# DeepFM-style recommender on one core: when ScalarE copies, and four instead of three matmuls in the last steps

## Chip, cores and metric

One core of a Trainium2 chip. The metric is the device time of one execution in microseconds (us), lower is better. The kernel before takes 350.41 us, the median of three runs (350.3 to 350.61).

## What is computed

A batch of 1024 rows, 26 sparse fields, 16-wide embeddings. Each field's index fetches one row of 26 x 16 numbers (its embedding for every field's table), so that a sample has an array `A` of 26 x 26 x 16 = 10816 numbers.

```python
X = X_sparse + offsets
fm1 = jnp.sum(fm1_emb[X], axis=1) + bias
fm1 = fm1 + X_dense @ fm1_dense_W.T + fm1_dense_b
A = jnp.transpose(emb_tables[:, X, :], (1, 0, 2, 3))
P = A * jnp.swapaxes(A, 1, 2)
fm2 = jnp.einsum('bijd,ij->b', P, mask)[:, None]
dnn = A.reshape(A.shape[0], DNN_IN)
dnn = dnn + jax.nn.relu(X_dense @ dense_W.T + dense_b)
h = jax.nn.relu(_bn(dnn @ W1.T + b1, g1, beta1))
h = jax.nn.relu(_bn(h @ W2.T + b2, g2, beta2))
out = h @ Wout.T + bout
return jax.nn.sigmoid(fm1 + fm2 + out)
```

`_bn` normalises over the batch, so the statistics of a layer need the whole of it.

## The kernel before

**Tiles and units.** The 10816 inputs of layer 1 are cut into 85 tiles of 128 (three for each field, and the fields' last 32 columns gathered four fields at a time into "tails" tiles). A tile times half the batch (512 columns) is a unit: 170 units, in the order of `UNITS`. For a unit PE computes the dense part into a PSUM buffer (`dense_product`, line 806), ACT applies relu in place (`make_relu`, line 505), PE adds the transposed gathered rows on top (`transpose`, line 828), ACT rounds the sum into `xhi` (`make_hi`, line 516), VectorE (DVE) takes the rest into `xlo` (`make_lo`, line 684), and PE multiplies with layer 1's weights (`layer1`, line 852).

**Layer 1** works with numbers split in two: for each of the two halves t of its 256 outputs three products, xhi with whi, xlo with whi, xhi with wlo. These are the matmuls i = 0 to 5 of a unit, `t, term = divmod(i, 3)`; i = 0 to 2 are the first half of the outputs, i = 3 to 5 the second.

**PE's loop** runs over steps j = 0 to 169 (`step`, line 877): layer 1 of unit j, then transposes of unit j+2 up to step 31, of units 34 and 35 in step 32 (the double step), of unit j+3 behind it, mixed with the dense product of unit j+4. Its first matmul of layer 1 marks the start of a step in the timeline. In the last six steps (`LATE`) only three of the six matmuls are issued; the others follow at the end in one sequence, first those of the first batch half, then those of the second. Units 168 and 169 leave out term 1.

**ACT's loop** (lines 519 to 541) is written out by hand in steps s of the same numbering. Each step issues, in order, cast (`make_hi`) and relu of unit s+4, then what else is due: the cast of a pair of weight tiles (`make_whi`, line 426, in steps 2, 6, 10, ...), one of six casts of the rest of the dense weights (`rest_part`, line 490, in `REST_STEPS`), tails copies (`keep_tails`, line 459), and keeps (`keep`, lines 441 to 447). Up to step 32 the relu stands behind the casts, from 33 on ahead of them. A keep copies part of a gathered field into `kept`, which DVE's pairwise products of later fields read; from field 1 on it waits for this field's own products (`prod_done`), since they read what it overwrites. A keep of fields 7 to 11 is two copies. ACT runs in order, so whatever waits holds the relu and cast behind it.

**DVE** makes `xlo`, `wlo`, and the products (`multiply`, line 662), each one waiting for the keeps of the field before. **POOL** issues the gathers (line 407), eight for each field, into four buffers; the gather of field f+4 waits for the last transpose, tails copy and keep of field f. **SP** issues weight loads; behind the last rest cast it writes the split dense weights to memory (line 332), reads them back in pieces (line 347), and only then goes on with W2 and the later weight loads. Step 36 is the first to use such a piece.

**The end.** DVE takes batch statistics of the first 128 outputs as soon as their two accumulators are done (line 744), aggregates, and normalises, with a square root from ACT between (`make_std`, line 546). ACT then writes h1 in four pieces (line 558). The same follows for the second 128 outputs, with pieces of 128, 128, 256 and 256 columns, the last on DVE. PE multiplies with W2 in `layer2` (line 915): four pieces of the first half, then eight one-column products (line 924), ten warm-up matmuls without use (`stay_warm`, line 783), then the second half. DVE's statistics of layer 2 (line 764), another normalisation and the last product (line 948) end the kernel.

Of the kernel before, what the change touches and what calls it, by code (L numbers as in the profile page):

```python
# [5 lines left out]
B = 1024  # L6
# [16 lines left out]
NU = 2 * NKT  # L23
# [16 lines left out]
MID_KT = 12  # L40
NKT_EARLY = D_FIRST // P
NSMALL = (NBT + NKT_EARLY) * DR
REST_STEPS = (21, 24, 25, 26, 27, 28)
KEPT_DVE = 7
KEPT2_FIRST = (0, 3)
EARLY_STEPS = 32

NA, NXT, NWRAW, NW, NPS = 4, 3, 4, 4, 4
KPC = 2
NCH = -(-NKT // KPC)  # L50
D_AHEAD, T_AHEAD = 4, 2
W_AHEAD = 6
LO_AHEAD = 5

G_FIRST = 4
LATE = 6
QB = HB // 2
NQ = B // QB

# [46 lines left out]
def turned_in(s):  # L106

    units = [s + 2] if s < EARLY_STEPS else [s + 2, s + 3] if s == EARLY_STEPS else [s + 3]
    return [u for u in units if 0 <= u < NU]


def products_in(s):

    def reached(at):
        return at + 2 + max(0, (at - 100) // 10)
    return range(reached(s - 1) + 1, min(reached(s) + 1, NU))
# [10 lines left out]
def chunk_users(c):  # L127
    return [j for j, (kt, _) in enumerate(UNITS) if kt // KPC == c]


def fm2_tiles(v):

    out = []
    for f in range(1, F):
        units = units_of(f)
        a, n = units[0], units[-1] - units[0] + 1
        if a <= v < a + n:
            out += [(f, t) for t in range(NBT) if a + t * n // NBT == v]
    return out


def product_count(f, t):

    return (f - 1) * NBT + t + 1 + max(f - SQ - 1, 0) * NBT + (t + 1 if f > SQ else 0)
# [5 lines left out]
def keeps_at(v):  # L150

    out = [(0, g) for g in range(2) if v == 3 + 2 * g]
    for f, t in fm2_tiles(v - 1):
        if (t + 1) % HALF == 0 and f < F - 1:
            out.append((f, t // HALF))
    return out


def first_units(u):
# [8 lines left out]
def recommender(nc, table, w1t, small, d1, xs, params, w2t, parts, out):  # L168
# [6 lines left out]
    with ctx:  # L175
# [3 lines left out]
        def pb(name, shape, dt):  # L179
            return ctx.enter_context(nc.psum_tensor(name, shape, dt))  # L180
# [74 lines left out]
        xps = [pb(f"xps{i}", [P, HB], f32) for i in range(NPS)]  # L255
        l2ps, logits = [xps[q][:, 0:QB] for q in range(NQ)], acc[0][0]
        ident16 = ident[:].bitcast(bf16)
        H1_ACT = ([(q * QB, (q + 1) * QB) for q in range(NQ)], [(0, P), (P, QB), (QB, 2 * QB), (2 * QB, 3 * QB)])
        H1_DVE = (3 * QB, 4 * QB)
        L2_ORDER = (0, 3, 1, 2)  # L260
        late_hi, late_lo = (gathr[:, (F - NA + i) % NA, :, :].rearrange("p t c -> p (t c)") for i in range(2))

        def x_at(slots, late, u):

            n = u - (NU - LATE + NXT)
            return slots[:, u % NXT, :] if n < 0 else late[:, n * HB:(n + 1) * HB]
# [153 lines left out]
        def _(act):  # L420
# [7 lines left out]
            def keep(f, g):  # L428

                tiles = slice(g * HALF, (g + 1) * HALF)  # L430
                src = gath[:, f % NA, tiles, 0:ROW].rearrange("p b (t d) -> p b t d", d=D_EMB)
                if f >= 1:

                    act.wait_ge(prod_done, product_count(f, (g + 1) * HALF - 1))
                if f == 0:
                    act.wait_ge(gathered[0][g], 16 * HALF)

                    act.wait_ge(turned, len(GROUPS))
                    act.wait_ge(idx_ready, 2)
                if f < SQ:  # L440
                    last = nc.scalar.copy(kept[:, tiles, f, :, :], src[:, :, SQ:F, :])  # L441
                    if KEPT_DVE <= f < SQ - 1:
                        last = nc.scalar.copy(kept[:, tiles, f + 1:SQ, f, :], src[:, :, f + 1:SQ, :])
                else:

                    c = f - SQ
                    last = nc.scalar.copy(kept[:, tiles, c + 1:SQ, c, :], src[:, :, f + 1:F, :])
                last.then_inc(keep_done, 1)
# [53 lines left out]
            def make_relu(u):  # L502

                act.wait_ge(d_done, u + 1)
                nc.scalar.activation(xps[u % NPS][:], xps[u % NPS][:], ACT.Relu).then_inc(relu_done, 1)  # L505

            def make_hi(u):

                act.wait_ge(t_done, u + 1)
                if u == NU - LATE + NXT:  # L510

                    act.wait_ge(fm1_done, F - NA + 2)
                elif NXT <= u < NU - LATE + NXT:

# [4 lines left out]
            for s in range(-D_AHEAD, NU):  # L519
                if s + D_AHEAD < NU and not -T_AHEAD < s <= EARLY_STEPS:  # L520
                    make_relu(s + D_AHEAD)
                if s == -T_AHEAD:
                    take_x(1)
                    make_whi(0)
                    chunk = 1
                for u in turned_in(s):
                    make_hi(u)
                if -T_AHEAD < s <= EARLY_STEPS:
                    make_relu(s + D_AHEAD)
                while chunk < NCH and 0 < chunk and max(0, 2 * KPC * chunk - W_AHEAD) <= s:  # L530
                    make_whi(chunk)
                    chunk += 1
                if s in REST_STEPS:
                    j, h = divmod(REST_STEPS.index(s), 2)
                    rest_part(j, HALVES[h])
                for u in turned_in(s):
                    for f, g in first_units(u):
                        keep_tails(f, g)
                for v in products_in(s):
                    for f, g in keeps_at(v):  # L540
                        keep(f, g)

            def make_std(t):

                act.wait_ge(aggr_done, t + 1)
                nc.scalar.activation(bn[:, 1, t:t + 1], mv[:, t, 1:2], ACT.Sqrt, bias=eps[:]).then_inc(std_done, 1)

            for t in range(NHT):
                make_std(t)
                act.wait_ge(norm_done, t + 1)  # L550
                if t == 0:

                    act.wait_ge(prod_done, product_count(F - 1, NBT - 1))
                for a, b in H1_ACT[t]:
                    if t and a == 2 * QB:

                        act.wait_ge(h1_dve, 1)
                    nc.scalar.activation(h1[:, t, a:b], acc[t][a // HB][:, a % HB:a % HB + b - a], ACT.Relu,
                                         bias=bn[:, 6, t:t + 1], scale=bn[:, 5, t:t + 1]).then_inc(h1_done[t], 1)
# [4 lines left out]
            for q in range(1, NQ):  # L564
                nc.scalar.activation(h2[:, q * QB:(q + 1) * QB], l2ps[q], ACT.Relu,
                                     bias=bn[:, 6, NHT:NHT + 1], scale=bn[:, 5, NHT:NHT + 1]).then_inc(h2_act, 1)
# [4 lines left out]
        def _(dve):  # L571
# [124 lines left out]
            for s in range(-T_AHEAD, NU):  # L696
# [4 lines left out]
                while chunk < NCH and max(0, 2 * KPC * chunk - LO_AHEAD) <= s:  # L701
                    make_wlo(chunk)
                    chunk += 1
                if s - 1 in REST_STEPS[:2 * (PARTS - 1)]:
                    j, h = divmod(REST_STEPS.index(s - 1), 2)
                    rest_rem(j, HALVES[h])
# [70 lines left out]
        def _(pe):  # L777
# [55 lines left out]
            def layer1(j, first, last):  # L833

                kt, g = UNITS[j]
                c = kt // KPC
                if first == 0:
                    if j == chunk_users(c)[0]:

                        pe.wait_ge(wlo_done, c + 1)  # L840
                    pe.wait_ge(lo_done, j + 1)
                    if j == 3:

                        pe.wait_ge(dense_ready, 5)
                for i in range(first, last):
                    t, term = divmod(i, 3)
                    if kt == NKT - 1 and term == 1:
                        continue
                    col = kt % KPC * H1 + t * P
                    weights = (wlo if term == 2 else whi)[:, c % NW, col:col + P]  # L850
                    moving = x_at(xlo, late_lo, j) if term == 1 else x_at(xhi, late_hi, j)
                    ins = nc.tensor.matmul(acc[t][g][:], weights, moving, start=(kt == 0 and term == 0),  # L852
                                           stop=(kt == NKT - 1 and term == 2))
                    if kt == NKT - 1 and term == 2:
                        ins.then_inc(acc_done[t][g], 1)
                if j < NU - LATE and last == 6:
                    ins.then_inc(mm_done, 1)
# [18 lines left out]

            def step(j):

                layer1(j, 0, 6 if j < NU - LATE else 3)
                for half in range(2):  # L880
                    for v in turned_in(j):
                        if v > T_AHEAD:
                            for q in (2 * half, 2 * half + 1):
                                transpose(v, q)
                    if j + D_AHEAD < NU:
                        dense_product(j + D_AHEAD, half)
# [20 lines left out]
                step(j)  # L907
            for g in range(2):
                for j in range(NU - LATE + g, NU, 2):
                    layer1(j, 3, 6)  # L910

            def layer2(t, a, b):

# [94 lines left out]
```

## Time and profile before

| | us |
|---|---|
| median of three runs | 350.41 |
| the profiled execution | 350.66 |
| its span, first to last instruction | 348.9 |
| PE busy | 340.9 |
| ACT busy | 265.2 |
| DVE busy | 234.4 |
| POOL busy | 212.0 |

The span is what the trace shows; about 1.8 us lie around it. PE is TensorE's matmuls, ACT is ScalarE, DVE is VectorE, POOL is GpSimd. Busy time of PE is the union of its matmuls, whose ends are modelled and overlap the next start; a short stop between two matmuls can therefore stay hidden in it, and is seen only in the distances of starts.

### The profile page before, as it was taken

The numbers are of one execution on the slowest core, as the hardware profiler recorded it, in microseconds if no ns is written. First come the engines' busy times: TensorE is split into PE (matmuls) and PEld (weight loads), VectorE is DVE, ScalarE is ACT, GpSimd is POOL, SyncE is SP. The second block draws the span as 40 slices with busy tenths as digits, with TensorE's granted clock in tenths as the row PEclk, the third lists the DMA queues.
The fourth block names the chain that finished last, engine by engine and source line by source line (L and its number), as shares of the span: only waits on it lengthen the run. The fifth ranks groups of instructions, "written<-read, shape, count | busy, mean of one in ns | idle before, by whom it ended". The sixth has DMA issues, their size and how long they took to land.

```text
span 348.9 us, 7020 instructions
## 1 busy us (share of the span) xinstructions
PE 340.9 (98%) x2160; PEld 281.6 (81%) x2160; DVE 234.4 (67%) x885; ACT 265.2 (76%) x528; POOL 212.0 (61%) x245
## 2 busy tenths in 40 slices
PE   6999999999999999999999999999999999999996
PEld 4778888788888887888888888878888888888775
DVE  4646566666655555665566776777878788778584
ACT  6677878988788788887788777777877777777744
POOL 6777777777777777757556677377776763000100
PEclk9999999999999999999999999999999999999999
DMA  5767777788876767667647667467676879100000
GB/s 155 196 199 214 212 223 218 227 257 288 225 217 200 226 194 203 194 195 205 193 130 208 180 186 221 139 187 215 195 198 178 199 183 160 36 2 2 0 2 0
DMA packets 22411, 59.84 MB, mean 172 GB/s; under 512 B 4936, under 2 KB 5320, under 8 KB 22376
## 3 DMA queue, kind: packets, MB, share of 16 engines
q0 software_dynamic: 13312, 44.42, 47.2%
q1 hardware_dynamic: 8920, 14.98, 13.8%
q8 instruction: 17, 0.28, 0.3%
q14 instruction: 18, 0.15, 0.1%
q10 hardware_dynamic: 144, 0.01, 0.0%
HBM read 58.69 MB, written 0.70 MB: 170 GB/s over the span
## 4 chain that ended last, share of the span: by engine, by line
PE 87%; POOL 3%; ACT 3%; issue 2%; DMA 2%; DVE 2%; DVEq 0%; ACTq 0%
PE acc L852 62%; PE xps L828 12%; PE xps L806 11%; POOL gath L407 3%; DMA gath<-table,idx 1%; ACT xps L505 1%; ACT xhi L516 1%; PE xps L915 1%; DMA kept<-xs 1%; PE acc L948 1%; DVE stats L764 0%; ACT whi L426 0%; ACT kept L441 0%; PE acc L783 0%; DVE xlo L684 0%
## 5 line engine op out<-in xcount | busy, mean ns | idle before, releaser
L407 POOL DMA_INDIRECT gath<-table,idx x208 | 202.5, 973 | 67.5 <-issue 58.3
L684 DVE TENSOR_TENSOR xlo<-xps,xhi 128x512 fp32r<-128x512 f32 x167 | 115.3, 691 | 100.2 <-ACT xhi L516 98.7
L852 PE MATMUL acc<-xhi,whi 128*128 128x512 f32 x334 | 145.3, 435 | 0.9 <-DVE xlo L684 0.9
L505 ACT ACTIVATE xps<-xps 128x512 f32<-128x512 f32 x170 | 99.4, 586 | 57.2 <-PE xps L806 56.4
L852 PE MATMUL acc<-xlo,whi 128*128 128x512 f32 x334 | 131.2, 393 | 0.0
L852 PE MATMUL acc<-xhi,wlo 128*128 128x512 f32 x334 | 131.2, 393 | 0.0
L516 ACT CAST xhi<-xps 128x512 fp32r<-128x512 f32 x167 | 98.9, 593 | 12.9 <-PE xps L828 12.7
L828 PEld LDWEIGHTS xps<-identr,gathr 128*128 128x128 f32 x624 | 81.4, 141 | 23.6 <-ACT xps L505 3.2
L806 PE MATMUL xps<-xd,dense 126*128 126x256 bf16 x340 | 90.5, 287 | 0.0
L828 PE MATMUL xps<-identr,gathr 128*128 128x128 f32 x624 | 83.8, 246 | 1.2 <-DMA gath<-table,idx 0.6
L852 PEld LDWEIGHTS acc<-xhi,wlo 128*128 128x128 f32 x334 | 62.7, 188 | 14.3
L852 PEld LDWEIGHTS acc<-xhi,whi 128*128 128x128 f32 x334 | 65.0, 195 | 9.0 <-issue 0.8
L852 PEld LDWEIGHTS acc<-xlo,whi 128*128 128x128 f32 x334 | 63.4, 190 | 7.2
L662 DVE CUSTOM_DVE_ANT_0 product<-gath,kept 128x16 f32<-128x16 f32 (+11 forms) x192 | 48.9, 262 | 0.0
L662 DVE CUSTOM_DVE_ANT_1 product<-gath,kept 128x208 f32<-128x208 f32 x104 | 38.3, 370 | 0.3
L399 POOL TENSOR_TENSOR fm<-fm,gath 128x8 f32<-128x8 f32 x25 | 6.8, 273 | 49.1 <-PE xps L828 37.1
L806 PEld LDWEIGHTS xps<-xd,dense 126*128 126x128 bf16 x340 | 33.2, 98 | 0.7 <-issue 0.5
L690 DVE TENSOR_TENSOR wlo<-wraw,whi 128x512 fp32r<-128x512 f32 x43 | 29.4, 685 | 1.3 <-ACT whi L426 1.3
L426 ACT CAST whi<-wraw 128x512 fp32r<-128x512 f32 x43 | 26.9, 626 | 0.0
L662 DVE DVE_READ_ACCUMULATOR2_ANT fm<- 128x1 f32 x296 | 24.5, 83 | 0.0
L441 ACT COPY kept<-gath 128x832 f32<-128x832 f32 x26 | 23.3, 898 | 0.0
L459 ACT COPY tails<-gath 128x128 f32<-128x128 f32 x48 | 14.7, 307 | 0.0
(82 smaller groups left out, 125.4 us busy)
## 6 DMA issues: line engine op xcount, KB each, us to landing
wraw<-w1t SPq DMA_DIRECT2D x43, 256.0 KB, 3.4
gath<-table,idx POOLq DMA_INDIRECT x208, 3.7
dense<-parts SPq DMA_DIRECT2D x24, 84.0 KB
parts<-dense SPq DMA_DIRECT2D x3, 227.7 KB, 3.5
dense<-d SPq DMA_DIRECT2D x1, 227.9 KB, 4.0
dense<-d SPq DMA_DIRECT2D x1, 227.5 KB, 3.5
kept<-small SPq DMA_DIRECT2D x1, 196.0 KB, 2.5
w<-w2t SPq DMA_DIRECT2D x1, 128.0 KB, 4.7
```

The lines of the kernel that those rows point to most:

```text
L407: nc.gpsimd.indirect_dma_start(gath[:, f % NA, t, :], None, table, bass.IndirectOffsetOnAxis(ap=idx[:, f, t:t + 1], axis=0)).then_inc(gath ...
L426: nc.scalar.copy(whi[:, c % NW, :], wraw[:, c % NWRAW, :]).then_inc(whi_done, 1)
L441: last = nc.scalar.copy(kept[:, tiles, f, :, :], src[:, :, SQ:F, :])
L459: nc.scalar.copy(tails[:, tiles, f % NTAIL, :], src).then_inc(tails_done, 1)
L505: nc.scalar.activation(xps[u % NPS][:], xps[u % NPS][:], ACT.Relu).then_inc(relu_done, 1)
L516: nc.scalar.copy(x_at(xhi, late_hi, u), xps[u % NPS][:]).then_inc(hi_done, 1)
L662: nc.vector.tensor_tensor_reduce(product[:, n % 2, 0:width].rearrange("p (j d) -> p j d", d=D_EMB), a[:, at:at + width].rearrange("p (j d) ...
L684: nc.vector.tensor_tensor(x_at(xlo, late_lo, u), xps[u % NPS][:], x_at(xhi, late_hi, u).bitcast(f32), ALU.subtract).then_inc(lo_done, 1)
L690: nc.vector.tensor_tensor(wlo[:, c % NW, :], wraw[:, c % NWRAW, :], whi[:, c % NW, :].bitcast(f32), ALU.subtract).then_inc(wlo_done, 1)
L806: ins = nc.tensor.matmul(xps[j % NPS][:, cols], dense[0:SPLIT_K, kt * P:(kt + 1) * P], xd[0:SPLIT_K, at:at + n], start=(half == 0), stop=( ...
L828: ins = nc.tensor.matmul(xps[j % NPS][:, q * P:(q + 1) * P].bitcast(f32r), rows, identr[:], start=False, stop=(q == HALF - 1), is_transpos ...
L852: ins = nc.tensor.matmul(acc[t][g][:], weights, moving, start=(kt == 0 and term == 0), stop=(kt == NKT - 1 and term == 2))
```

## The change

- ACT's keeps are taken from a new list, `keeps_in(s)`: a keep is issued one step behind the step in which it was due before, and two steps behind where the next step casts weights.
- Two of the six rest casts move by a step: `REST_STEPS` ends with 26, 28, 29 in place of 26, 27, 28.
- In step 32, with its two casts, the relu of unit 36 stands between them and no longer behind both. (In all earlier steps it stays behind the one cast.)
- The square root for the second half of layer 1 (`make_std(1)`) is issued ahead of the last of the four h1 pieces of the first half, no longer behind it.
- In steps 164 to 168 four layer-1 matmuls are issued and not three (`FILL`); the closing sequence has one less for each of these units. Step 169 stays at three.

```diff
-REST_STEPS = (21, 24, 25, 26, 27, 28)
+REST_STEPS = (21, 24, 25, 26, 28, 29)
...
+FILL = 4
...
+def keeps_in(s):
+
+    def step_of(made):
+        return made + (2 if (made + 1 + W_AHEAD) % (2 * KPC) == 0 else 1)
+    return [keep for made in (s - 2, s - 1) if step_of(made) == s for v in products_in(made) for keep in keeps_at(v)]
...
-                for u in turned_in(s):
+                for i, u in enumerate(turned_in(s)):
+                    if i:
+                        make_relu(s + D_AHEAD)
                     make_hi(u)
-                if -T_AHEAD < s <= EARLY_STEPS:
+                if -T_AHEAD < s < EARLY_STEPS:
                     make_relu(s + D_AHEAD)
...
-                for v in products_in(s):
-                    for f, g in keeps_at(v):
-                        keep(f, g)
+                for f, g in keeps_in(s):
+                    keep(f, g)
...
+            make_std(0)
             for t in range(NHT):
-                make_std(t)
                 act.wait_ge(norm_done, t + 1)
...
                 for a, b in H1_ACT[t]:
+                    if t == 0 and b == B:
+                        make_std(1)
...
-                layer1(j, 0, 6 if j < NU - LATE else 3)
+                layer1(j, 0, 6 if j < NU - LATE else FILL if j < NU - 1 else 3)
...
-                    layer1(j, 3, 6)
+                    layer1(j, FILL if j < NU - 1 else 3, 6)
```

## Rows read from the trace of the kernel before

**Rows 1.** The page, part 1: busy us, share of the span, instructions by engine.

```profile
PE 340.9 (98%) x2160; PEld 281.6 (81%) x2160; DVE 234.4 (67%) x885; ACT 265.2 (76%) x528; POOL 212.0 (61%) x245
```

**Rows 2.** Timeline of PE: start, length; starts of steps 5, 28, 29, 32, 33, 34, 45, 64, 65, 164.

```profile
23.60 0.48 PE L852 MATMUL acc<-xhi,whi 128*128 128x512 f32 x1
...
67.32 0.48 PE L852 MATMUL acc<-xhi,whi 128*128 128x512 f32 x1
...
69.78 0.50 PE L852 MATMUL acc<-xhi,whi 128*128 128x512 f32 x1 [0.33 <-DVE xlo L684]
...
75.53 0.48 PE L852 MATMUL acc<-xhi,whi 128*128 128x512 f32 x1
...
78.09 0.48 PE L852 MATMUL acc<-xhi,whi 128*128 128x512 f32 x1
...
80.18 0.48 PE L852 MATMUL acc<-xhi,whi 128*128 128x512 f32 x1
...
101.04 0.48 PE L852 MATMUL acc<-xhi,whi 128*128 128x512 f32 x1
...
136.93 0.48 PE L852 MATMUL acc<-xhi,whi 128*128 128x512 f32 x1
...
139.22 0.48 PE L852 MATMUL acc<-xhi,whi 128*128 128x512 f32 x1
...
326.77 0.48 PE L852 MATMUL acc<-xhi,whi 128*128 128x512 f32 x1
```

**Rows 3.** Timeline of ACT behind the cast of step 62, up to the next relu.

```profile
136.30 0.63 ACT L426 CAST whi<-wraw 128x512 fp32r<-128x512 f32 x1
136.82 0.31 ACT L459 COPY tails<-gath 128x128 f32<-128x128 f32 x1
137.02 0.90 ACT L441 COPY kept<-gath 128x832 f32<-128x832 f32 x1
137.81 0.37 ACT L443 COPY kept<-gath 128x192 f32<-128x192 f32 x1
138.07 0.60 ACT L505 ACTIVATE xps<-xps 128x512 f32<-128x512 f32 x1
```

**Rows 4.** The page, part 5, ACT's two groups: busy, mean ns, idle before.

```profile
L505 ACT ACTIVATE xps<-xps 128x512 f32<-128x512 f32 x170 | 99.4, 586 | 57.2 <-PE xps L806 56.4
L516 ACT CAST xhi<-xps 128x512 fp32r<-128x512 f32 x167 | 98.9, 593 | 12.9 <-PE xps L828 12.7
```

**Rows 5.** Timeline of ACT: one of the six rest casts, step 26.

```profile
67.09 0.63 ACT L490 CAST dense<-dense 112x521 bf16<-112x521 f32 x1
```

**Rows 6.** Timeline of ACT: the first keep of field 17, step 110.

```profile
228.91 0.62 ACT L447 COPY kept<-gath 128x512 f32<-128x512 f32 x1 [0.68 <-DVE fm L662]
```

**Rows 7.** Timeline of SP's queue: the first read of the split dense weights.

```profile
75.13 1.19 SPq L347 DMA_DIRECT2D dense<-parts  x3
```

**Rows 8.** Timeline of POOL: the last gather.

```profile
290.69 0.95 POOL L407 DMA_INDIRECT gath<-table,idx  x1 [0.30 <-issue]
```

**Rows 9.** Timeline of PE: transposes of step 164; layer 2, first and second half.

```profile
327.69 0.36 PE L828 MATMUL xps<-identr,gathr 128*128 128x128 f32 x2
...
336.83 1.89 PE L915 MATMUL xps<-kept,w 128*128 128x256 f32 x8
...
339.85 2.10 PE L915 MATMUL xps<-kept,w 128*128 128x128 f32 x10
```

**Rows 10.** Timeline of DVE: the last statistics of layer 1.

```profile
337.03 0.70 DVE L744 BATCH_NORM_STATS2 stats<-acc 128x6 f32<-128x512 f32 x1 [0.84 <-PE acc L852]
```

**Rows 11.** Timeline of ACT: the h1 pieces of the first half, then the root.

```profile
335.61 1.94 ACT L558 ACTIVATE kept<-acc,bn 128x256 f32<-128x256 f32 x4 [1.00 <-DVE bn L737]
338.00 0.29 ACT L546 ACTIVATE bn<-mv,eps 128x1 f32<-128x1 f32 x1 [0.46 <-DVE mv L753]
```

**Rows 12.** Stretches: busy of PE, PEld, DVE, ACT, POOL; granted clock, DMA share, GB/s.

```profile
344.80:346.80 2.00, 1.99 (x16) 1.90 (x16) 0.47 (x2) 1.13 (x3) 0.00 (x0) 1.00 0.00 0
346.90:348.80 1.90, 0.00 (x0) 0.00 (x0) 0.00 (x0) 0.10 (x1) 0.00 (x0) 0.71 0.04 2
```

## Prediction, made before the changed kernel was run

> **What bounds the kernel now.** Read the busy shares first: TensorE (PE) is busy 98% of the span [rows 1]. So no engine can be "made faster" here; what can be won is only time in which PE stood still, and the busy share is no good measure of it, because the modelled ends of matmuls hide short stops. The second view is therefore the timeline of PE, read at the first layer-1 matmul of each step (a step: six layer-1 matmuls, four transposes, two dense products). Step 45 begins at 101.04 and step 64 at 136.93: 19 undisturbed steps, 1.889 each, 1.888 as the median of all [rows 2]. Steps 5 to 164 run from 23.60 to 326.77, that is 303.17, where 159 steps of 1.888 make 300.19. The surplus is 2.98. Step 32, the double step, has four transposes more; I take 0.30 for them, since the last four transposes before 331.00 begin about 0.087 apart (0.35), and its second half is longer by 0.13 than a plain step's. **2.68 us of stalls** stay in these 159 steps.
>
> Where they are: step 64 takes 2.29 (0.40 too much), step 28 takes 2.46 (0.57), step 32 takes 2.56 (0.67, so 0.37 of stall), step 33 takes 2.09 (0.21) [rows 2]. By the same reading steps 12, 44, 76, 84 and 112 lose 0.25, 0.14, 0.15, 0.14 and 0.45. That is 2.68 together; what is left, some 0.2 in five steps, is balanced by steps a few hundredths short.
>
> The third view says why. On ScalarE (ACT) step 62 issues, behind its relu and cast, the weight cast (136.30), a tails copy, and both copies of a keep (137.02 and 137.81); only at 138.07 does the relu of step 63 start, and it runs 0.60, until 138.67 [rows 3]. PE's transposes of that unit begin at 138.72, 0.05 later. ACT runs in order, so a relu is late when the optional work ahead of it is long. How much fits: starts on ACT follow each other by about 0.1 less than the duration, thus 0.52 weight cast, 0.20 tails, 0.79 and 0.26 keep, 1.77 in step 62. Relu (0.586) and cast (0.593) [rows 4], less 0.1 each, take 0.98 of the 1.888, which leaves 0.91; a relu may be late by about 0.75 more (a step's layer-1 part of 1.40, less 0.58 of relu and 0.06 of hand-over). Limit: about 1.65. The weight cast and a keep in one step pass it. All steps listed above follow such a pair (10, 42, 62, 74, 82, 110) or the crowd of steps 24 to 30, with its rest casts of 0.63 [rows 5].
>
> A second cause sits at step 110: ACT stands 0.68 for VectorE's product before the keep [rows 6], with the next relu queued behind; that is step 112's 0.45.
>
> **The change part by part.**
> *Keeps a step later, and off weight-cast steps.* No copy is added or taken away; 50 keeps move one or two steps. Each pair above is split: step 62 keeps 0.72, step 63 gets 1.05, both under 0.91 or within the limit. This removes 0.25 + 0.14 + 0.40 + 0.15 + 0.14 + 0.45 = 1.53. The wait at 228.91 goes too, since the product is then a step old.
> *Rest casts.* Steps 26 to 29 hold 1.05, 0.8, 0.52, 0.52 in place of 1.85, 0.52, 0.52, 0. The stall of step 28 goes: 0.57. The last rest cast ends some 1 us later, and with it the write of parts on SP's queue, the load of the dense weights behind it (issued at 75.13 [rows 7]), W2 and the next raw weights. Step 36 needs them first, at about 85.4: ten microseconds later, where landings take 3 to 5. Cost 0.
> *Relu between the casts.* Step 33's 0.21 is the relu of unit 36 queued behind two casts; it starts one cast (0.48) earlier. The 0.37 in step 32 waits for relu 35, late behind the keep of step 30, which moves to 31 behind that relu. Gain 0.58 together. What is late next is the low part of unit 35, 0.4 later, used two steps on: covered.
> *What waits for a keep.* POOL's gathers: four fields ahead. The last keep of a field is up to 3.8 later; the last gather is issued by 291.64 [rows 8] and PE transposes its field from about 318. VectorE's products of the next field come at least one step behind the keep. Cost 0.
> Middle part: 1.53 + 0.57 + 0.58 = 2.68, all of the stall. I take **2.6**, since the small surpluses in the crowd's first steps, 24 and 25, have no reason to go. Ends: 1.3 if half of the crowding only changes place, 2.7 if all goes.
>
> *The fourth layer-1 matmul (FILL).* Five matmuls (steps 164 to 168) move from the end of layer 1 into steps that wait. In step 164, begun at 326.77, three matmuls (0.31 and twice 0.23) are through at 327.54 and the transposes start at 327.69, held by the relu [rows 2, 9]; in step 165 they wait 0.23. A matmul takes 0.23, so the fourth costs 0.09 and nothing, and the restart after a stop is 0.04 to 0.08 dearer than running on; the sum is within 0.03 of nothing at the point where VectorE's statistics of the first half start. At the other end 5 x 0.23 = 1.15 goes: layer 1 ends at 335.68 in place of 336.83. VectorE idled 0.84 there for its last statistics [rows 10]; so the second half's normalisation is 0.81 earlier.
> *The square root ahead of the last h1 piece.* Now the four pieces start 0.457 apart from 335.61 (1.94 less 0.57, by three), the root follows at 338.00 [rows 11]. Then: three pieces end at 337.09, the root starts at 337.19 (338.00 less 0.81), the fourth piece behind it at 337.40 and is done at 337.96, where now it is done at 337.55. PE waits for that piece. Its two matmuls, eight one-column products and ten warm-up matmuls stand between it and the first matmul of the second half: from the seventh of the eight rows at 336.83, thus 338.12, to 339.85, 1.73 [rows 9]. From 337.96 + 0.07 that gives 339.76 in place of 339.85. So the 0.81 that VectorE wins is eaten by PE's queue, and **0.1** remains. Ends: -0.1 (if the fourth piece is 0.2 later than I think) and 0.8 (if PE is not held).
>
> The sum: the profiled execution took 350.66 (span 348.9 and 1.8 around it). 350.66 - 2.6 - 0.1 = 347.96. The median of the runs is 350.41, 0.25 below, so 347.7 to 347.8: **347.8**.
>
> **The rivals.**
> 1. *The tail is won too.* If the fourth piece does not hold PE, the end comes 0.8 earlier instead of 0.1: 347.0. For it: the 0.84 of idle is real. Against: the order of PE's queue.
> 2. *Half of the stalls change place.* Ten steps now get a tails copy and a keep together (4, 31, 35, 49, 67, 75, 87, 101, 120, 139); with 1.3 recovered: 349.1. Against: such pairs stand in steps 68, 88 and 108 now, and no stall follows.
> 3. *Slower.* If a tails copy and a keep in one step is already too much, each of the ten costs what step 62's crowd costs, 0.40: 4.0, and 347.8 + 4.0 = 351.8. It decides from an optional load above 1.65; the largest of the ten, step 49, has 0.20 + 0.79 + 0.37 = 1.36.
> 4. *The copies only move.* Stalls follow them at the same size, nothing is won: 350.4.
> 5. *The clock falls in the tail.* PE now stands in four short gaps between 335.7 and 338.0. In the trace the granted clock stays 1.00 through 344.80 to 346.80, behind a gap of about 0.7 to 1.0, and is lower only where PE has ended (0.71 behind 346.90) [rows 12]. At 1.2 in place of 2.4 GHz the 1.73 and the next 0.8 of PE work would double: +2.5, 350.3. [...] The trace speaks against it for gaps of this size.
>
> **How the numbers follow.** Forecast 63%, own range 347.3 to 348.2; rival 1 13%; rival 2 15%; rival 4 4%; rival 5 2%; rival 3 3%. The range takes in the forecast and rivals 1 and 2: 346.8 to 349.3. Within 0.2% (0.7 us, about what a measurement can tell from no change) means 349.7 to 351.1: rivals 4 and 5, 6%. Slower 3%, faster 91%.
>
> **What would show it.** In the new profile the steps behind 62, 110 and 28 take 1.89; step 32 about 2.2 and step 33 1.89; step 5 to step 164 takes 300.5 in place of 303.2. ACT's wait for VectorE's product is gone. Layer 1 ends 1.15 closer to the start of its last step; VectorE has no idle before its last layer-1 statistics; PE does wait for the fourth h1 piece, and the ten warm-up matmuls run straight into the second half. I am wrong if new steps above 1.95 stand behind 49, 75 or 139, or if the first layer-1 statistics come more than 0.1 later against step 164.

## The result, and the profile after

The changed kernel takes **347.20 us** (median of six runs, 346.90 to 347.59) against 350.48 of the kernel before, run beside it (six runs). The ratio is 0.9908, 95% interval 0.9896 to 0.9921: 3.3 us faster, where 2.7 were forecast. The profiled execution took 347.17, with a span of 345.4 in place of 348.9, 3.5 shorter.

The page of the changed kernel, part 1, against [rows 1]; then the first line of part 4, the chain that ended last, in the kernel before and in the changed one:

```profile
PE 338.4 (98%) x2160; PEld 281.1 (81%) x2160; DVE 235.0 (68%) x885; ACT 265.6 (77%) x528; POOL 213.6 (62%) x245
...
PE 87%; POOL 3%; ACT 3%; issue 2%; DMA 2%; DVE 2%; DVEq 0%; ACTq 0%
...
PE 95%; DVE 2%; DMA 1%; ACT 1%; issue 0%; SPq 0%
```

The instructions are the same, yet PE's busy time falls by 2.5, and its share stays at 98% of a shorter span: much of the time in which PE stood still had been counted as busy. In the chain ScalarE's share falls from 3% to 1%, and does so in the repeats of both kernels too; the shares of POOL and DMA come from the first steps and differ between repeats. What changed is best read from the stretches. The timeline of PE, starts of steps 5, 28, 29, 32, 33, 34, 64, 65 and 164 of the changed kernel:

```profile
23.15 0.48 PE L863 MATMUL acc<-xhi,whi 128*128 128x512 f32 x1
...
66.57 0.48 PE L863 MATMUL acc<-xhi,whi 128*128 128x512 f32 x1
68.46 0.48 PE L863 MATMUL acc<-xhi,whi 128*128 128x512 f32 x1
...
74.13 0.48 PE L863 MATMUL acc<-xhi,whi 128*128 128x512 f32 x1
76.35 0.48 PE L863 MATMUL acc<-xhi,whi 128*128 128x512 f32 x1
78.24 0.48 PE L863 MATMUL acc<-xhi,whi 128*128 128x512 f32 x1
...
134.84 0.48 PE L863 MATMUL acc<-xhi,whi 128*128 128x512 f32 x1
136.72 0.48 PE L863 MATMUL acc<-xhi,whi 128*128 128x512 f32 x1
...
323.57 0.48 PE L863 MATMUL acc<-xhi,whi 128*128 128x512 f32 x1
```

Steps 28, 33 and 64 take 1.89, 1.89 and 1.88, where [rows 2] had 2.46, 2.09 and 2.29. Step 32 takes 2.22: its four more transposes cost 0.33. Every other step between 5 and 164 lies within 0.02 of 1.888. Steps 5 to 164 take 300.42 in place of 303.17, so 2.75 less. Step 5 begins 0.45 earlier, and from step 164 to the end it is 21.80 in place of 22.09, 0.29 less. 2.75 + 0.45 + 0.29 is the 3.49 of the two spans.

The end of the changed kernel, the timelines of ACT, DVE and PE (start, length, idle before and its releaser):

```profile
332.47 1.48 ACT L569 ACTIVATE kept<-acc,bn 128x256 f32<-128x256 f32 x3 [1.00 <-DVE bn L748]
333.92 0.29 ACT L555 ACTIVATE bn<-mv,eps 128x1 f32<-128x1 f32 x1
334.12 0.55 ACT L569 ACTIVATE kept<-acc,bn 128x256 f32<-128x256 f32 x1
335.22 1.72 ACT L569 ACTIVATE kept<-acc,bn 128x128 f32<-128x128 f32 x4 [0.55 <-DVE bn L748]
```

```profile
332.36 1.29 DVE L755 BATCH_NORM_STATS2 stats<-acc 128x6 f32<-128x512 f32 x2
...
337.20 1.73 DVE L775 BATCH_NORM_STATS2 stats<-xps 128x6 f32<-128x256 f32 x4 [1.11 <-PE xps L926]
```

```profile
333.18 2.24 PE L926 MATMUL xps<-kept,w 128*128 128x256 f32 x8 [0.47 <-ACT kept L569]
335.26 0.34 PE L935 MATMUL acc<-dense,xd 126*128 126x1 bf16 x8
335.46 1.25 PE L794 MATMUL acc<-ident 128*128 128x256 bf16 x10
336.55 1.91 PE L926 MATMUL xps<-kept,w 128*128 128x128 f32 x10
```

DVE makes its last two statistics of layer 1 in one go: the 0.84 of idle in [rows 10] is gone. But the idle has only moved: it waits 1.11 for PE ahead of layer 2's statistics, where it waited 0.51 (shown further below). ACT is done with the fourth piece at 334.67, PE runs its two matmuls and the warm-up straight through, and the second half starts at 336.55 although its first h1 piece was there at about 335.7.

### The profile page after: what moved, and what is told of

Read it like the earlier page. It is cut to its first block, busy times and chain, and to the rows that moved or that the text cites. A ratio compares the mean times of both kernels' runs of the same rounds, so it can differ in the third digit from the quotient of the medians.

```text
span 345.4 us, 7020 instructions
## 1 busy us (share of the span) xinstructions
PE 338.4 (98%) x2160; PEld 281.1 (81%) x2160; DVE 235.0 (68%) x885; ACT 265.6 (77%) x528; POOL 213.6 (62%) x245
## 4 chain that ended last, share of the span: by engine, by line
PE 95%; DVE 2%; DMA 1%; ACT 1%; issue 0%; SPq 0%
PE acc L863 67%; PE xps L817 13%; PE xps L839 12%; PE acc L880 1%; PE xps L926 1%; DMA kept<-small 1%; PE acc L959 1%; DVE stats L775 1%; PE xps L794 0%; DVE stats L755 0%; PE acc L794 0%; DVE xlo L695 0%; ACT xhi L524 0%; ACT kept L569 0%; DVE kept L607 0%
```

## Experiments

All times from step 164 on are called the tail here: 22.09 before, 21.80 in the changed kernel. Where a stall is named, it is the excess of a step over 1.888 in the profiled execution.

### Only ScalarE's loop: mid_only

`FILL` and the root as in the kernel before, the rest as changed.

```diff
-                layer1(j, 0, 6 if j < NU - LATE else FILL if j < NU - 1 else 3)
+                layer1(j, 0, 6 if j < NU - LATE else 3)
...
-                    layer1(j, FILL if j < NU - 1 else 3, 6)
+                    layer1(j, 3, 6)
...
-            make_std(0)
             for t in range(NHT):
+                make_std(t)
...
-                    if t == 0 and b == B:
-                        make_std(1)
```

> Only the three edits of ScalarE's loop (keeps, rest casts, relu between the casts); FILL and the square root as before. Theory A (2.7 us of stalls in the steps, 0.3 in the tail): steps 5 to 164 take 300.4 to 300.5, the tail from step 164 on is that of the kernel before (22.1), in all 2.7 to 3.2 us faster than before, 347.3 to 347.8. Rival (the tail edits carry more than 0.5): 348.2 or slower.

347.56, ratio to before 0.9914 (0.9899 to 0.9928). Steps 5 to 164 take 300.45, the tail 22.11. So the three edits of ScalarE's loop carry 2.7 of the gain, as expected.

### Only the fourth matmul: fill_only

The kernel before with 4 in place of 3 at these two places (3 for the last step); the root stays behind the pieces.

```diff
-                layer1(j, 0, 6 if j < NU - LATE else 3)
+                layer1(j, 0, 6 if j < NU - LATE else 4 if j < NU - 1 else 3)
...
-                    layer1(j, 3, 6)
+                    layer1(j, 4 if j < NU - 1 else 3, 6)
```

> The kernel before with nothing but the fourth layer-1 matmul in steps 164 to 168; the square root stays behind all pieces. Theory A: steps 5 to 164 unchanged at 303.2; the last layer-1 statistics without the 0.84 of idle; PE's queue is free 0.3 to 0.5 earlier than with the root ahead; 0.4 to 0.6 us faster than before, about 349.95. Theory B (without the moved root nothing is won, since ScalarE is busy with the pieces): within 0.2 of before.

350.09, ratio 0.9988 (0.9978 to 0.9997). Steps 5 to 164 take 303.29 with every stall of the kernel before, the tail is 21.57: 0.52 shorter, more than in the changed kernel with both edits. The trace bears out theory A. The time is only 0.3 below the kernel before, less than the 0.4 to 0.6 expected, and by itself would not tell the two theories apart.

### The root back behind the four pieces: std_behind

```diff
-            make_std(0)
             for t in range(NHT):
+                make_std(t)
                 act.wait_ge(norm_done, t + 1)
...
-                    if t == 0 and b == B:
-                        make_std(1)
```

> The changed kernel with the second square root behind all four h1 pieces, as before. Theory A (PE's queue decides the tail: with the root ahead of the fourth piece, that piece is done 0.3 later and holds two matmuls, eight one-column products and ten warm-up matmuls): PE begins the second half of layer 2 about 0.3 to 0.4 earlier, so 0.2 to 0.35 us faster than the changed kernel, about 346.9. Theory B (the root decides, as the change's order suggests): the root starts 0.3 to 0.4 later and the end comes 0.3 to 0.4 later, about 347.6.

347.14, ratio to before 0.9898 (0.9881 to 0.9914). Its tail is 21.59, 0.21 shorter than that of the changed kernel. The timelines of ACT and PE in this kernel:

```profile
332.62 1.93 ACT L567 ACTIVATE kept<-acc,bn 128x256 f32<-128x256 f32 x4 [1.01 <-DVE bn L746]
334.44 0.30 ACT L555 ACTIVATE bn<-mv,eps 128x1 f32<-128x1 f32 x1
335.74 1.72 ACT L567 ACTIVATE kept<-acc,bn 128x128 f32<-128x128 f32 x4 [1.00 <-DVE bn L746]
```

```profile
333.33 1.98 PE L924 MATMUL xps<-kept,w 128*128 128x256 f32 x8 [0.47 <-ACT kept L567]
335.14 0.34 PE L933 MATMUL acc<-dense,xd 126*128 126x1 bf16 x8
335.35 1.25 PE L792 MATMUL acc<-ident 128*128 128x256 bf16 x10
336.44 1.95 PE L924 MATMUL xps<-kept,w 128*128 128x128 f32 x10
```

Against step 164 (323.57 there, 323.72 here) the root is 0.37 later and the second half's pieces likewise; yet the fourth piece is done earlier, so PE comes to the second half 0.26 earlier (12.72 in place of 12.98 behind step 164). PE's queue, not the root, sets the tail. Five other kernels with the root ahead of the fourth piece have tails of 21.77 to 21.81, so a difference of 0.21 is well clear of the spread. The whole time does not tell the two kernels apart; why is seen in the next section.

### Fewer warm-up matmuls: warm_2

```diff
-            stay_warm(10, acc[0][1])
+            stay_warm(2, acc[0][1])
```

> The changed kernel with two instead of ten warm-up matmuls between the halves of layer 2. Theory A (PE's queue holds the second half: 8 x 0.109 = 0.87 of it is warm-up): the second half starts when its first h1 piece is there, 0.7 to 0.8 earlier, layer 2's statistics 0.6 earlier, in all 0.6 us faster than the changed kernel, about 346.6. Rival (the clock falls because PE idles): granted clock below 1.00 before the last product, and no gain or a loss of up to 2.

347.04, ratio to before 0.9898 (0.9882 to 0.9914). The tail is 21.22, 0.58 shorter than in the changed kernel. In the timelines PE's second half now begins 0.06 behind its first h1 piece (335.60 and 0.45):

```profile
335.60 1.72 ACT L569 ACTIVATE kept<-acc,bn 128x128 f32<-128x128 f32 x4 [0.55 <-DVE bn L748]
```

```profile
335.85 0.38 PE L794 MATMUL acc<-ident 128*128 128x256 bf16 x2
336.11 2.13 PE L926 MATMUL xps<-kept,w 128*128 128x128 f32 x10
```

The granted clock does not fall while PE works. The stretches of this kernel (busy of PE, PEld, DVE, ACT, POOL; clock, DMA share, GB/s) show 1.00 on both sides, with PE idle for a quarter of the first (it stays 1.00 up to 343.00, where PE is all but done):

```profile
333.00:335.00 2.00, 1.53 (x7) 0.95 (x6) 1.86 (x9) 2.00 (x5) 0.00 (x0) 1.00 0.00 0
335.00:337.00 2.00, 2.00 (x18) 1.51 (x18) 1.35 (x6) 1.45 (x5) 0.00 (x0) 1.00 0.00 0
```

Yet the kernel as a whole is only 0.16 below the changed one, where 0.6 was expected, and the intervals overlap. In its profiled execution something came back in step 23, which takes 2.48. The timeline of PE there:

```profile
58.88 0.36 PE L839 MATMUL xps<-identr,gathr 128*128 128x128 f32 x2 [0.36 <-DMA gath<-table,idx]
```

PE waits for the gather of field 4. std_behind has the same wait (0.48). In both, PE had gone through step 4, which also waits for a gather, without a stop; in the changed kernel's execution it lost 0.23 there. So step 24 begins at 59.37 in warm_2, 0.37 later than the 59.00 of the changed kernel, and 0.58 less 0.37 is the 0.21 by which the spans differ.

### GpSimd a little late: pool_late

Four small operations, each waiting for the one before, ahead of field 3's gathers.

```diff
+                    if f == 3:
+                        for i in range(4):
+                            nc.gpsimd.memset(spare[:], 0.0).then_inc(spare_done, 1)
+                            pool.wait_ge(spare_done, i + 1)
```

> The changed kernel with four small operations more on GpSimd ahead of field 3's gathers, about 1 us. Theory A (the gathers of field 4, issued back to back since the start, now arrive just when step 23 wants them, so time won before step 23 is no longer won at the end): step 23 is 0.6 to 1.1 longer, and so is the kernel, about 348.0. Theory B (the gathers still have about 1 us of slack there): step 23 unchanged, the kernel as the changed one.

348.33, ratio to before 0.996 (0.9942 to 0.9979), some 1.1 slower than the changed kernel. Its eleven runs spread widely, from 347.90 to 351.23. Field 3's gathers are issued 1.5 later than in the changed kernel. But the profiled execution doesn't show the expected place: it lost 1.14 in step 4, ahead of anything the edit touches, and only 0.08 in step 23. Step 5 begins at 24.16 there, and began at 24.23 in a repeat of the kernel before, without this edit (last section of experiments). The time is what theory A foretold, but its mechanism is not shown, since PE came to step 23 late already. What sets a gather's landing in the first steps stays open.

### Keeps back in their old steps: keeps_same_step

```diff
-                for f, g in keeps_in(s):
-                    keep(f, g)
+                for v in products_in(s):
+                    for f, g in keeps_at(v):
+                        keep(f, g)
```

> The changed kernel with the keeps back in their old steps; the new rest casts, the relu between the casts, FILL and the root stay. Theory A (load of ScalarE per step, limit 1.65): the stalls of steps 12, 44, 64, 76, 84, 96 and 112 are back (1.57), that of step 28 in part (0.2 to 0.5, since the keep of field 4 still meets a weight cast and a rest cast in step 26), step 32 is 0.3 longer; steps 5 to 164 take 302.5 to 302.9, the kernel 349.2 to 349.6. Rival (the gain of the changed kernel came from elsewhere, such as transfers that land earlier): below 348.5.

349.80, ratio 0.9982 (0.9973 to 0.9992). Steps 5 to 164 take 303.07, more than the 302.5 to 302.9 expected, because step 28 came back whole. All seven stalls are back at their sizes (step 12 0.25, 44 0.14, 64 0.40, 76 0.14, 84 0.14, 96 0.04, 112 0.45), and step 32's 0.34. Step 28 has its 0.57. ACT's timeline of steps 26 and 27 in this kernel:

```profile
66.31 0.60 ACT L434 CAST whi<-wraw 128x512 fp32r<-128x512 f32 x1
66.82 0.63 ACT L498 CAST dense<-dense 112x521 bf16<-112x521 f32 x1
67.35 0.89 ACT L449 COPY kept<-gath 128x832 f32<-128x832 f32 x1
68.14 0.58 ACT L524 CAST xhi<-xps 128x512 fp32r<-128x512 f32 x1
```

Between 66.31 and the next cast at 68.14 stand 1.83 of optional work. As long as the keep is there, moving the rest casts of steps 27 and 28 helps nothing.

### Keeps alone: keeps_only

The kernel before with `keeps_in`, nothing else.

> The kernel before with the keeps moved and nothing else. Theory A: the stalls of steps 12, 44, 64, 76, 84, 96, 112 go (1.57), that of step 28 goes (0.57) even with the old rest steps, because step 27 then holds 0.52 + 0.79 = 1.31, below the limit; step 32 is 0.3 shorter, step 33 keeps its 0.21. Steps 5 to 164 take 300.6 to 300.9, the kernel 347.7 to 348.1. Rival (the rest casts have to move too): step 28 or 29 keeps 0.2 or more, 348.2 or slower.

348.14, ratio 0.9936 (0.9924 to 0.9948). Steps 5 to 164 take 300.85, in the expected band. The seven stalls are gone, step 32 is 0.32 shorter, step 33 keeps its 0.21. But step 29 has 0.19 and step 30 0.02 left, so here the rival was right on the place: with old rest steps the crowd is too dense still. Step 27 holds a rest cast and a keep, 1.30 by ACT's starts; that this is below the limit was the wrong step of the expectation (the limit of these first steps stands under keeps_plus_one).

### The relu behind both casts: relu_behind

```diff
-                for i, u in enumerate(turned_in(s)):
-                    if i:
-                        make_relu(s + D_AHEAD)
+                for u in turned_in(s):
                     make_hi(u)
-                if -T_AHEAD < s < EARLY_STEPS:
+                if -T_AHEAD < s <= EARLY_STEPS:
```

> The changed kernel with the relu of step 32 behind both casts again. Theory A: step 33 is 0.21 longer, step 32 unchanged, nothing else; 0.2 us slower than the changed kernel. Rival (the relu between the casts did more, by way of the low part of unit 35): step 32 changes too.

347.52, ratio 0.9918 (0.9903 to 0.9932). Step 33 has 0.21 more, step 32 is unchanged, steps 5 to 164 take 300.61. As expected.

### One step behind, weight cast or not: keeps_plus_one

```diff
-        return made + (2 if (made + 1 + W_AHEAD) % (2 * KPC) == 0 else 1)
+        return made + 1
```

> The changed kernel with every keep exactly one step behind, also where that is a weight-cast step (eleven such pairs: steps 2, 14, 34, 46, 66, 86, 98, 114, 122, 138, 146). Theory A (only the load counts): the largest, step 46, has 0.52 + 0.79 + 0.37 = 1.68, at the limit; at most 0.1 of stall there and none elsewhere, the kernel within 0.2 of the changed one. Theory B (a weight cast with a keep is too much as such): stalls of 0.1 to 0.4 behind most of the eleven, 1 to 2 us slower.

347.77, ratio 0.9922 (0.9909 to 0.9935): some 0.6 slower than the changed kernel. Two of the eleven pairs cost something, the two largest: step 48 has 0.35, two steps behind step 46, and step 68 has 0.21, two behind step 66. The others cost 0.03 or nothing, as far as can be told (the pair of step 2 falls on step 4, which has 0.19 here, but it waits for a gather and has from nothing to 1.14 in kernels without that pair). So neither theory as written: load counts and not the meeting with a weight cast, but the limit is lower than 1.65. ACT in step 46 and in step 66, each up to the next relu:

```profile
104.01 0.63 ACT L434 CAST whi<-wraw 128x512 fp32r<-128x512 f32 x1
104.52 0.90 ACT L449 COPY kept<-gath 128x832 f32<-128x832 f32 x1
105.32 0.48 ACT L451 COPY kept<-gath 128x320 f32<-128x320 f32 x1
105.68 0.60 ACT L513 ACTIVATE xps<-xps 128x512 f32<-128x512 f32 x1
...
142.10 0.63 ACT L434 CAST whi<-wraw 128x512 fp32r<-128x512 f32 x1
142.62 0.90 ACT L449 COPY kept<-gath 128x832 f32<-128x832 f32 x1
143.41 0.32 ACT L451 COPY kept<-gath 128x128 f32<-128x128 f32 x1
143.61 0.60 ACT L513 ACTIVATE xps<-xps 128x512 f32<-128x512 f32 x1
```

The loads are 1.67 (105.68 less 104.01) and 1.51 (143.61 less 142.10; the next expectation still counts it as 1.57). Load less stall is then 1.32 and 1.30. In the kernel before, by the same reading, it is 1.37 for step 62 (1.77, 0.40), 1.38 for step 42 (1.52 from 98.38 to 99.90, 0.14), and 1.31 for step 74 (1.46, 0.15). So from step 33 on the limit is **1.30 to 1.38**. The two groups differ in the hand-over: from the relu's end to PE's transposes 0.05 to 0.06 pass behind steps 62 and 42, and 0.14 to 0.15 behind 46, 66 and 74. Why is not shown. In the first 32 steps, where the cast and not the relu comes next, the limit is lower: step 10 (1.50, 0.25) and step 26 (1.83, 0.57) give 1.25 and 1.26.

### A copy more, away from weight casts: tails_twice

```diff
+                        if s in (49, 62):
+                            nc.scalar.copy(spare[:, (49, 62).index(s), :].rearrange("p (t c) -> p t c", c=TAILW),
+                                           gath[:, f % NA, g * HALF:(g + 1) * HALF, TAIL:ROW])
                         keep_tails(f, g)
```

> The changed kernel with one more 128-element copy (about 0.20 of ScalarE's time, into a spare tile) in step 49 and one in step 62. From keeps_plus_one and the kernel before, the optional load from which PE stalls two steps later is read as 1.36, not 1.65: step 62 (1.77) gave 0.40, step 46 (1.68) 0.35, step 66 (1.57) 0.21, step 42 (1.51) 0.14. Step 49 goes from 1.36 to 1.56, step 62 from 0.72 to 0.92. Theory A (limit 1.36): step 51 is 0.20 longer, step 64 unchanged, all others too. Theory B (limit 1.65, and the stalls of keeps_plus_one come from the weight cast): no step is longer.

347.65, ratio 0.9921 (0.9908 to 0.9934). ACT in step 49 of this kernel, then the starts of PE's steps 51 and 52:

```profile
110.06 0.31 ACT L550 COPY spare<-gath 128x128 f32<-128x128 f32 x1
110.26 0.31 ACT L468 COPY tails<-gath 128x128 f32<-128x128 f32 x1
110.47 0.90 ACT L450 COPY kept<-gath 128x832 f32<-128x832 f32 x1
111.26 0.47 ACT L452 COPY kept<-gath 128x320 f32<-128x320 f32 x1
111.62 0.59 ACT L514 ACTIVATE xps<-xps 128x512 f32<-128x512 f32 x1
```

```profile
110.70 0.48 PE L867 MATMUL acc<-xhi,whi 128*128 128x512 f32 x1
...
112.77 0.48 PE L867 MATMUL acc<-xhi,whi 128*128 128x512 f32 x1
```

The load is 1.56 (110.06 to 111.62) and step 51 takes 2.07, 0.18 too much; step 64 has nothing. There is no weight cast in step 49. Load less stall is 1.38, so the limit that was read from other kernels holds here, in a step without a weight cast. (In the profiled execution 0.38 and 0.27 more were lost in steps 4 and 23, both of which wait for a gather.)

### Both kernels again: before_again and after_again

> The kernel before once more, for the spread of its first 24 steps. Steps 5 to 164 303.1 to 303.3, the tail 22.1, both within 0.1; only step 4, which waits for a gather, may differ by 0.3 or more.

> The changed kernel once more. If the wait for a gather in step 23, seen in two variants (0.48 and 0.59), depends on how early PE gets through step 4, then step 4 and step 23 together lose 0.2 to 0.6 here, in one place or the other, and step 24 begins between 59.0 and 59.4; steps 24 to 164 and the tail repeat within 0.05.

| profiled execution | time | step 5 begins | steps 5 to 164 | tail |
|---|---|---|---|---|
| before | 350.66 | 23.60 | 303.17 | 22.09 |
| before_again | 351.48 | 24.23 | 303.31 | 22.14 |
| changed | 347.17 | 23.15 | 300.42 | 21.80 |
| after_again | 347.65 | 23.62 | 300.41 | 21.81 |

The repeats are one execution each. The middle and the tail repeat within 0.14 and 0.05. The beginning doesn't: step 5 begins at 24.23 in place of 23.60, and at 23.62 in place of 23.15. The lost time was not in step 4 in before_again, as expected, but ahead of it (step 4 at 22.34, without a stop of its own). In after_again step 24 begins at 59.46, 0.06 above the expected band, with no wait in step 23.

## Why the prediction was right, and where it was not

**What bounds the kernel, and the 2.68 of stalls: right.** They were read from the starts of PE's steps, and 2.75 of them and of the last small surpluses went. Of this the keeps alone carry 2.32 (303.17 less 300.85), the relu between the casts 0.19 (relu_behind), and the rest casts what is left, 0.24, of which keeps_only shows 0.21. I had taken 2.6, since I saw no reason for the surpluses of steps 24 and 25 to go; they went with the others.

**Load limit: mis-sized.** The step was "a relu may be late by about 0.75 more". Runs show a limit of 1.30 to 1.38, not 1.65. What I left out stands in [rows 4]: the relu waits for the dense product, whose last matmul begins just ahead of the next step and takes 0.28. In the trace of before step 65 begins at 139.22 and its relu at 139.50:

```profile
139.50 0.58 ACT L505 ACTIVATE xps<-xps 128x512 f32<-128x512 f32 x1 [0.32 <-PE xps L806]
```

Of the 0.75 thus 0.28 is used up before it can start: 0.47, and 0.91 + 0.47 = 1.38; this working was made after the runs, and fits them. The distance of starts on ACT, from which the loads were added, was right. The Trainium skill ("ScalarE: Activation LUTs", section "What ACT_TABLE_LOAD costs") states that back-to-back ACTIVATEs overlap by about 93 ns; the trace shows 0.10 for copies too, with ones of 0.90 that are followed after 0.79 to 0.80. The forecast held because the largest of the new loads, step 49's 1.36, is just at the limit and cost nothing. That was luck: rival 3 stood at its threshold, where I saw 0.3 of room, and tails_twice shows what one small copy more does.

**Rest casts: the gain was put down to the wrong edit.** "The stall of step 28 goes: 0.57" stood under the move of the rest casts. With that move and old keeps all 0.57 remain; with the keeps moved and old rest steps 0.21 remain. Steps 28 to 30 lost 0.64 together (0.57 and 0.07): taking the keep out of step 26 wins 0.43 of it, and only then the rest casts win the other 0.21. The sum did not suffer, because both edits are in the change.

**Double step, steps 32 and 33: right.** 0.34 and 0.21 went, 0.37 and 0.21 were forecast, the first with the keeps (keeps_only) and the second with the relu (relu_behind); the four transposes cost 0.33 and not 0.30.

**Step 112: consistent, not separated.** Its load by copies alone is below the limit; the 0.68 of waiting for the product is what lifts it above. The wait is no longer among ACT's waits. No run removes the wait and leaves the keep in its step.

**What waits for a keep, and SP's queue: right.** The first read of the split dense weights is issued 1.0 later against step 5 (75.71 and 23.15, for 75.13 and 23.60), and no step behind step 32 is longer for it or for a keep.

**The tail: right mechanism, term too small.** PE's queue does eat most of the 0.84: the second half starts 0.10 earlier (12.98 behind step 164 in place of 13.08), as worked out. In part two misses cancel there. The fourth piece was done 11.10 behind step 164, where 11.19 follows from the prediction; but from the first matmul on that piece to the second half PE took 1.83 (334.72 to 336.55), not 1.73, because after its waits the last two first-half matmuls start 0.32 apart and not 0.21. The fourth layer-1 matmul (`FILL`) also cost a little, not nothing: the first layer-1 statistics start 0.07 later against step 164 (5.93 for 5.86), and layer 1's last matmul starts 1.08 earlier, not 1.15. What I did not count is behind the start of the second half. In the kernel before, the second h1 piece of that half was itself late, done at 340.11 when PE had begun at 339.85:

```profile
339.31 1.72 ACT L558 ACTIVATE kept<-acc,bn 128x128 f32<-128x128 f32 x4 [1.01 <-DVE bn L737]
...
340.69 1.73 DVE L764 BATCH_NORM_STATS2 stats<-xps 128x6 f32<-128x256 f32 x4 [0.51 <-PE xps L915]
```

Now it waits ready, and PE needs 0.65 in place of 0.84 to DVE's first statistics. 0.10 + 0.19 = 0.29. That the root ahead of the fourth piece costs is shown: 0.21 of the tail.

**The start: not in the sum.** 0.45 of the difference between the first two traces lie ahead of step 5. The repeats differ by as much between equal kernels, so this is no gain of the change. The median's 3.3 is 0.2 to 0.3 above 2.75 + 0.29 = 3.04, which is inside its interval (2.8 to 3.6 by the ratio). Rivals 1 to 5 did not occur; rival 5's clock stayed at 1.00 even with fewer warm-up matmuls.

A version that beats both kernels is not established. warm_2 has the shortest tail (0.58 less), but its time lies within the changed kernel's interval, because the wait for field 4's gather in step 23 took back in the profiled execution what was won.

## What to carry to other kernels

Where the bounding engine is 98% busy, read the distances of its step starts, not its share: two equal busy shares hid 2.7 us. For an engine that serves it in order, add up the optional work of each step and compare it with the slack, counted from the moment at which the next due instruction has its input and not from when the engine is free; then spread it so that no step passes it. And before an instruction is moved ahead to free one engine, ask what stands behind the one that it delays: here a root won 0.37 for DVE and lost 0.26 on PE.

## What was not expected

- The stalls are exact: seven of them came back within 0.01 in a kernel with other edits around them, while the start of step 5 varies by 0.6 between executions of the same kernel.
- From step 33 on, a stall follows a load above 1.30 to 1.38 nearly one to one, two steps later (0.14 at 1.52, 0.18 at 1.56, 0.35 at 1.67, 0.40 at 1.77; 0.21 at 1.51 is the one out of order).
- Time won before step 23 can be lost there: the gathers of the first five fields are issued back to back, 0.95 with 0.30 between, and field 4's second half is issued by 54.7 to 55.0 in the changed kernel, warm_2 and std_behind and first needed at 58.2 to 58.5. In warm_2 and std_behind PE came there early and waited. The issue does not settle the landing: in tails_twice it ended at 56.2, and PE went on at 58.89 as in warm_2 (58.88), where it had ended at 54.8.
